# A graph network's carries, softmax scans, last sums and one product share placed anew

## The diff under test

Six edits: (1) `carries` is no phase of its own but runs in the phase `unpack`, on VectorE after `keep_s` is complete, and on TensorE. (2) It, and its counterpart for the first order, keeps `lead` and `trail` in `K.H` in the form that softmax wants, and softmax reads them there. (3) In layer two's weighted sums, GpSimd multiplies only 16 of the 32 features of the fourth head; ScalarE copies the other 16, turned, into PSUM (`turned`), and VectorE multiplies them from there. (4) `permute_ranked` does its first chunk ahead of the first one-hots of the ranks. (5) Half of the rows of layer four's products stay in SBUF (`HELD = 2`). (6) `last_sums` has three `acc` and three `row` buffers and two load buffers instead of four, two and four, and ScalarE works in another order.

```diff
@@ class Places, vector, and the new class Carries, vector @@
+        for x in (lead, trail):
+            st.did(v.tensor_scalar(x, x, 1.0, -NEG, ALU.subtract, ALU.mult))
         st.settle()
@@ carries() becomes a class; its steps on VectorE and TensorE stay as they were @@
+class Carries:
+    def __init__(self, ph, K, O):
+        self.K, self.O = K, O
+        spans = K.H[:].rearrange("p c d -> p (c d)")
+        self.lead, self.trail = spans[:, 0:EC], spans[:, EC:2 * EC]
...
@@ softmax_weights @@
-        lead, trail = ph.sb("lead", [P, EC]), ph.sb("trail", [P, EC])
+        spans = K.H[:].rearrange("p c d -> p (c d)")
+        lead, trail = spans[:, 0:EC], spans[:, EC:2 * EC]
...
-                st.step(v.tensor_tensor_scan(lead[:], keep, keep, 1.0, ALU.mult, ALU.mult))
-                st.step(v.tensor_tensor_scan(trail[:, EC - 2::-1], O.keep[:, :0:-1], O.keep[:, :0:-1], 1.0, ALU.mult, ALU.mult))
-                for x in (lead, trail):
-                    st.step(v.tensor_scalar(x[:], x[:], 1.0, -NEG, ALU.subtract, ALU.mult))
+                st.settle()
@@ weighted_sums @@
+        turned = [ph.ps(f"turned{k}", [P, D // 2, CH]) for k in range(2)] if W == HEADS else None
...
                         for h in range(W):
-                            g.tensor_tensor(acc[j][:, h * D:(h + 1) * D, 1:], inp[j][:, :, 0:D].rearrange("p c d -> p d c"),
-                                            ex[:, h, bass.ds(t * CH, CH)].unsqueeze(1).to_broadcast([P, D, CH]), ALU.mult).then_inc(s_terms, 1)
+                            d = D if h < HEADS - 1 else D // 2
+                            g.tensor_tensor(acc[j][:, h * D:h * D + d, 1:], inp[j][:, :, 0:d].rearrange("p c d -> p d c"),
+                                            ex[:, h, bass.ds(t * CH, CH)].unsqueeze(1).to_broadcast([P, d, CH]), ALU.mult).then_inc(s_terms, 1)
...
+                        if W == HEADS:
+                            v.wait_ge(s_tu, t + NBUF + 1)
+                            v.wait_ge(s_row[k], i * 2 + j // 2 + 1)
+                            st.did(v.tensor_tensor(acc[j][:, W * D - D // 2:W * D, 1:], turned[k][:],
+                                                   ex[:, W - 1, bass.ds(t * CH, CH)].unsqueeze(1).to_broadcast([P, D // 2, CH]), ALU.mult))
...
+                def turn_rows(i, j):
+                    k, t = j % 2, i * NBUF + j
+                    act.wait_ge(s_in[j], 16 * i + 16)
+                    act.nop(nofuse=True)
+                    act.wait_ge(s_acc, t + 2)
+                    act.nop(nofuse=True)
+                    act.copy(turned[k][:], inp[j][:, :, D // 2:D].rearrange("p c d -> p d c")).then_inc(s_tu, 1)
...
                     for j in range(NBUF):
                         wide_keep(i * NBUF + j + 1, (j + 1) % 2)
+                        if W == HEADS:
+                            turn_rows(*((i, j + 1) if j + 1 < NBUF else (i + 1, 0)))
                         turn_back(i, j)
@@ permute_ranked, VectorE @@
-                rk.vector_start(v)
...
+                chunk(0, 0, 0, W)
+                rk.vector_start(v)
+                rk.vector_turn(v, 0, 0, (0, 1))
+                turn(0, 1, (1, 0))
@@ first_sums, norm, second_product @@
+HELD = 2
-                            to = zs[m - 1][:, c0:c1] if m else res[:, bass.ds(i * W + c0, c1 - c0)]
+                            to = zs[m - HELD][:, c0:c1] if m >= HELD else res[:, bass.ds(i * (HELD * W) + m * W + c0, c1 - c0)]
...
-        zi = [ph.sb(f"zi{b}", [P, 3 * W]) for b in range(NZ)]
+        zi = [ph.sb(f"zi{b}", [P, (4 - HELD) * W]) for b in range(NZ)]
@@ last_sums @@
-    HB, NBUF = CB // 2, 4
+    HB, NBUF, NY, NR = CB // 2, 3, 2, 3
...
-                for n in range(NH):
-                    if n + 2 < NH:
-                        relu(n + 2)
-                    if n + 1 < NH:
-                        turn(n + 1)
-                    if n + 2 < NH:
-                        wide_keep(n + 2)
+                relu(2)
+                turn(1)
+                relu(3)
+                for n in range(NH - 2):
+                    wide_keep(n + 2)
+                    turn(n + 2)
+                    if n + 4 < NH:
+                        relu(n + 4)
```

More of the change, by code:

```diff
@@ L733, in __init__ @@
         self.first_i = sb(f"{name}_first_i", [P, 1], I32)
-def carries(nc, K, O):
-    with phase(nc, f"ca_{O.name}") as ph:
-        lead, trail = ph.sb("lead", [P, EC]), ph.sb("trail", [P, EC])
[L741 to L753, removed]
-                st.step(v.tensor_tensor_scan(trail[:, EC - 2::-1], O.keep[:, :0:-1], O.keep[:, :0:-1], 1.0, ALU.mult, ALU.mult))
[L755 to L781, removed]
@@ new lines, with vector, tensor @@
+class Carries:
[3 more added lines that the diff above has]
+        self.lead, self.trail = spans[:, 0:EC], spans[:, EC:2 * EC]
+        self.f, self.m, self.base, self.spare, self.r = (ph.sb(f"c_{x}", [P, 1]) for x in ("f", "m", "base", "spare", "r"))
+        self.wide = [ph.sb(f"c_wide{n}", [P, P]) for n in range(3)]
+        self.whole = ph.sb("c_whole", [P, P])
+        self.pt = [ph.ps(f"c_pt{n}", [P, P]) for n in range(3)]
+        self.s_own, self.s_wide, self.s_t = (ph.sem(f"c_{x}") for x in ("own", "wide", "t"))
+    def vector(self, v):
+        S, K, O = self, self.K, self.O
+        st = Steps(v, S.s_own)
+        lead, trail, whole, pt, f, m, base, spare, r = S.lead, S.trail, S.whole, S.pt, S.f, S.m, S.base, S.spare, S.r
+        st.did(v.memset(trail[:, EC - 1:EC], 1.0))
+        st.step(v.tensor_tensor_scan(lead[:], O.keep[:], O.keep[:], 1.0, ALU.mult, ALU.mult))
+        st.step(v.tensor_tensor_scan(trail[:, EC - 2::-1], O.keep[:, :0:-1], O.keep[:, :0:-1], 1.0, ALU.mult, ALU.mult))
+        for n, x in enumerate((lead[:, EC - 1:EC], trail[:, 0:1], O.keep[:, 0:1])):
+            v.tensor_copy(S.wide[n][:], x.to_broadcast([P, P])).then_inc(S.s_wide, 1)
+        st.step(v.tensor_reduce(f[:], lead[:], AX.X, ALU.add))
+        st.did(v.tensor_scalar(m[:], f[:], 0.5, None, ALU.is_gt))
+        st.did(v.tensor_scalar(base[:], K.pcol[:], float(EC), -1.0, ALU.mult, ALU.add))
+        st.step(v.tensor_scalar(spare[:], K.pcol[:], float(EP), None, ALU.add))
+        st.step(v.tensor_tensor(r[:], f[:], base[:], ALU.add))
+        st.step(v.tensor_tensor(r[:], r[:], spare[:], ALU.subtract))
+        st.step(v.tensor_tensor(r[:], r[:], m[:], ALU.mult))
+        st.step(v.tensor_tensor(r[:], r[:], spare[:], ALU.add))
+        st.did(v.tensor_copy(O.mend_i[:], r[:]))
+        v.wait_ge(S.s_t, 3)
+        st.did(v.tensor_copy(O.span[:], pt[0][:]))
+        st.did(v.tensor_copy(whole[:], pt[1][:]))
+        st.did(v.memset(O.joins[:, P - 1:P], 0.0))
+        st.step(v.tensor_copy(O.joins[:, 0:P - 1], pt[2][:, 1:P]))
+        st.step(v.tensor_tensor(whole[:], whole[:], O.joins[:], ALU.mult))
+        st.did(v.tensor_scalar(O.span_neg[:], O.span[:], 1.0, -NEG, ALU.subtract, ALU.mult))
+        st.did(v.tensor_scalar(O.back_neg[:], whole[:], 1.0, -NEG, ALU.subtract, ALU.mult))
+        st.did(v.tensor_scalar(O.join_neg[:], O.joins[:], 1.0, -NEG, ALU.subtract, ALU.mult))
+        for x in (lead, trail):
+            st.did(v.tensor_scalar(x, x, 1.0, -NEG, ALU.subtract, ALU.mult))
+        st.settle()
+    def tensor(self, pe):
+        S = self
+        for n in range(3):
+            pe.wait_ge(S.s_wide, n + 1)
+            pe.transpose(S.pt[n][:], S.wide[n][:], S.K.ident[:]).then_inc(S.s_t, 1)
@@ L991, in _ @@
                 wide_keep(0, 0)
+                if W == HEADS:
+                    turn_rows(0, 0)
                 with act.Fori(0, quads - 1) as i:
@@ L998, in _ @@
                         wide_keep((quads - 1) * NBUF + j + 1, (j + 1) % 2)
+                        if W == HEADS:
+                            turn_rows(quads - 1, j + 1)
                     turn_back(quads - 1, j)
@@ L1060, in turn @@
                     rk.vector_turn(v, i, k, to)
-                with v.Fori(0, pairs - 1) as i:
+                chunk(0, 0, 0, W)
+                rk.vector_start(v)
+                rk.vector_turn(v, 0, 0, (0, 1))
+                turn(0, 1, (1, 0))
+                with v.Fori(0, pairs - 2) as i:
                     st.loop(i, 2 * (W + 3))
                     rk.st.loop(i, 2)
[L1065 to L1068, removed]
+                    turn(i + 1, 0, (i + 1, 1))
+                    turn(i + 1, 1, (i + 2, 0))
+                st.end_loop(pairs - 2)
+                rk.st.end_loop(pairs - 2)
                 turn(pairs - 1, 0, (pairs - 1, 1))
@@ L1101, in unpack @@
             ph.sem(x) for x in ("own", "prev", "key", "put", "tab", "init", "first", "dst", "out"))
+        ca = Carries(ph, K, K.o_s)
         pairs = EC // CH // 2
@@ L1165, in _ @@
                 st.settle()
+                ca.vector(v)
+            @block.tensor
+            def _(pe):
+                ca.tensor(pe)
 MUL, MOUT, KH = 16, 8, 16
@@ L1663, in first_sums @@
         a = [ph.sb(f"a{k}", [P, SG, D]) for k in range(2)]
```

(62 more changed lines are left out.)

34 lines of the change are left out of this document (19 added, 15 removed).

## The program it belongs to

```python
x = x + L0(relu(layernorm(x)))   # attention over 200000 edges, 1 head
x = x + L1(relu(layernorm(x)))   # attention, 4 heads of 32 features
x = x + L2(relu(layernorm(x)))   # edge network, summed by dst
x = x + L3(relu(layernorm(x)))   # edge MLP with two batch norms, summed by src
# L1: e = leaky_relu(a_src[src] + a_dst[dst]); e = exp(e - segment_max(e)[src])
#     att = e / segment_sum(e)[src];  out = mean_h segment_sum(att * hp[h, dst])
# L3: h = relu(bn(ef @ W1 + b1)); h = relu(bn(h @ W2 + b2)); segment_sum(h, row)
```

## Where the time went without the edit

| | value |
|---|---|
| median of the runs | 10833.33 us |
| the profiled execution, its time | 10837.97 us |
| its span | 10836.3 us |
| GpSimd busy | 7845.8 us (72%) |
| VectorE busy | 6170.5 us (57%) |
| TensorE busy | 4343.2 us (40%) |
| ScalarE busy | 2784.5 us (26%) |
| indirect DMAs issued by GpSimd at four lines, 1568 each | 1652.8, 1520.9, 1490.5 and 1481.6 us |

### Its profile

The page is one execution under the profiler, slowest core; times in us unless marked ns, Lnnn a source line. Parts: engine busy times, 40 slices in busy tenths (PEclk is TensorE's granted clock), DMA queues, the critical chain, the costliest instruction groups (busy, mean ns, idle before and its releaser), DMA issues. The chain is left out here.

```text
span 10836.3 us, 100198 instructions
## 1 busy us (share of the span) xinstructions
PE 4343.2 (40%) x23880; PEld 2587.4 (24%) x23880; DVE 6170.5 (57%) x15269; ACT 2784.5 (26%) x5786; POOL 7845.8 (72%) x7564
## 2 busy tenths in 40 slices
PE   3556773001333333300012999999981111111142
PEld 3445552000222222200011333333320111111121
DVE  8998883062555555528853999999972111111154
ACT  0001220040111111104741666666650000000043
POOL 5777777766777777766977777777757777777726
PEclk9999999999999999999999999999995555555575
DMA  6724442151222222233641222222211111111154
GB/s 215 234 27 98 109 111 56 18 201 37 67 64 67 63 67 63 68 134 146 237 158 28 39 40 40 40 40 40 40 30 28 37 34 37 37 34 37 37 190 137
DMA packets 801867, 862.30 MB, mean 80 GB/s; under 512 B 570870, under 2 KB 683391, under 8 KB 788637
## 3 DMA queue, kind: packets, MB, share of 16 engines
q1 hardware_dynamic: 519498, 467.41, 14.3%
q0 software_dynamic: 231360, 145.15, 7.9%
q10 hardware_dynamic: 50802, 247.85, 6.2%
HBM read 472.16 MB, written 399.63 MB: 80 GB/s over the span
## 5 line engine op out<-in xcount | busy, mean ns | idle before, releaser
L611 POOL DMA_INDIRECT net_g_st<-tab,net_g_ix x1568 | 1652.8, 1054 | 522.1 <-issue 498.4
L1084 POOL DMA_INDIRECT perm<-pm_buf,pm_ix x1568 | 1520.9, 970 | 526.9 <-issue 496.4
L611 POOL DMA_INDIRECT sort_g_st<-table_rows,sort_g_ix x1568 | 1490.5, 951 | 507.2 <-issue 504.0
L611 POOL DMA_INDIRECT z_g_st<-tabB,z_g_ix x1568 | 1481.6, 945 | 513.5 <-issue 499.9
L1324 DVE TENSOR_TENSOR net_pr<-net_pp,net_hk 128x1024 f32<-128x1024 f32 x1176 | 1411.4, 1213 | 190.1 <-PE net_pp L1430 119.8
L1721 DVE TENSOR_TENSOR_SCAN z_a<-keep_s,z_a 128x28 f32<-128x28 f32 x1760 | 317.9, 259 | 1602.7 <-DMA z_a<-fill_s 1602.4
L558 PE MATMUL pm_rk_look<-pm_rk_run_sb,pm_rk_oh_hi_t 98*128 98x128 f32 x1568 | 571.2, 488 | 1182.4 <-DVE pm_rk_before L515 1167.1
L1745 PE MATMUL z_pz<-ident,z_g_st 128*128 128x128 f32 x784 | 233.5, 397 | 1805.6 <-DMA z_g_st<-tabB,z_g_ix 1805.6
L1430 PE MATMUL net_pp<-net_fT,wall 32*128 32x512 f32 x4704 | 898.7, 644 | 28.4 <-DVE net_pr L1324 26.4
L1439 PE MATMUL net_py<-net_pr,sel 128*32 128x512 f32 x4704 | 765.2, 613 | 0.7 <-ACT net_o L1580 0.7
L558 PEld LDWEIGHTS pm_rk_look<-pm_rk_run_sb,pm_rk_oh_hi_t 98*128 98x128 f32 x1568 | 411.2, 323 | 1263.0 <-DVE pm_rk_before L515 1261.4
(11 more groups left out here) (450 smaller groups left out, 11724.9 us busy)
## 6 DMA issues: line engine op xcount, KB each, us to landing
rowsS<-ws_row SPq DMA_DIRECT2D x56, 1848.0 KB
fill_d<-sort_zero ACTq DMA_DIRECT2D x73, 784.0 KB
sort_rk_krow<-key_rows ACTq DMA_DIRECT2D x56, 896.0 KB
pm_rk_krow<-key_rows ACTq DMA_DIRECT2D x56, 896.0 KB
fill_s<-sort_zero ACTq DMA_DIRECT2D x38, 784.0 KB
unpack_in<-perm SPq DMA_DIRECT2D x8, 3724.0 KB
ws_in<-perm SPq DMA_DIRECT2D x56, 532.0 KB, 7.3
pm_in<-fill_d SPq DMA_DIRECT2D x56, 504.0 KB
```

Source lines behind the costliest of these rows:

```text
L611: g.indirect_dma_start(S.st[k][:, j, :], None, S.table, bass.IndirectOffsetOnAxis(ap=S.ix[k][:, j:j + 1], axis=0)).then_inc(S.s_rows[k], 16)
L1084: g.indirect_dma_start(out, bass.IndirectOffsetOnAxis(ap=ix[k][:, j:j + 1], axis=0), buf[k][:, j, :], None).then_inc(s_put[k], 16)
```

## On the chip

The kernel needs nearly the same time, 0.47% less.

The changed kernel takes 10779.84 us (median of 5 runs, 10775.89 to 10789.57) where the kernel before takes 10832.79 us (10826.17 to 10834.07) beside it: a ratio of 0.9953, interval 0.9938 to 0.9967, 53 us. A second set of five runs of the same two kernels gave 10774.93 against 10826.97 us, again 0.9953 (0.9939 to 0.9966). It is faster, by half of the 101 us that were forecast, and the median lies above the range.

The account below looks back on a forecast made before the run. Each phase ends in a barrier and its slowest engine sets the time. The gains 60 + 13 + 5 + 18 + 2 + 3 = 101 us gave 10732 us, 8 times in 10 between 10700 and 10775.

Parts of the forecast that it names:

- VectorE's slack shrinks to 1.76 - 0.68 = 1.08 us ... 56 x 1.08 = 60 us: Layer two's weighted sums: VectorE's wait per stage, less its new multiply, becomes the bound; 60 us gained over 56 stages.
- 0.6 was estimated: Layer two's weighted sums: ScalarE's extra copy takes an estimated 0.6 us and fits in its 2.85 us wait a stage.
- 12.8 us goes: Carries: they ran alone from 4856.26 to 4869.08; beside the unpacking they hide behind GpSimd's scatters, saving 12.8 us.
- the kept scans give nothing in layer two's softmax: Layer two's softmax: no gain, since the first scan still waited 0.47 us for its fill rows after the removed work.
- the 5 us in the first layer's: First layer's softmax: the load is a quarter as wide, so the kept scans save perhaps 5 us.
- activating two blocks ahead: Last sums: gives back half of VectorE's 36.3 us of waiting over 28 blocks, nearly all for transposes: 18 us.
- the shorter lead of the loads: Last sums: this and having only three buffers keep the rest of VectorE's 36.3 us wait, beyond the 18 us regained.
- The small terms: Starting the ranks after the first chunk, 2 us; narrower loads and stores around the second product, 3 us.
- the one large term: Layer two's weighted sums: 60 us of the 101 us forecast, from moving half a product off GpSimd.
- the phases bound by gathers not move: Phases bound by gathers: no change in time.

## Afterwards

### Why the prediction was half right

**The cause of the gain.** The change makes the kernel 53 us faster, of 101 us forecast. GpSimd set layer two's weighted sums, and taking half of one product of four off it made them 26.6 us shorter (766.8 to 740.2 us). With the old weighted sums put back alone they took 766.7 us. That is the largest part of the 53 us. The carries beside the unpacking gave 6.4 us, the scans of `keep` that softmax now finds ready 5.5 us in the first layer, the last sums 8.8 us, the earlier first chunk of the permutation 5.8 us and the second product 8.5 us. Of these only the weighted sums and the carries were also put back alone; the others are read from the phases of the two profiles. That makes 61.6 us in the profiled pair. The rest, nearly all of it in the phases bound by indirect DMAs, took 13.1 us of it back in that pair, which leaves 48.5 us. Nearly all of that is drift: GpSimd was busy with its indirect DMAs for 11.8 us longer in that profile than before (6157.6 against 6145.8 us), and in a second profile of the same changed kernel, whose span is 65.2 us below that of the kernel before, for only 0.9 us longer (6146.7).

**The step that failed: "VectorE's slack shrinks to 1.76 - 0.68 = 1.08 us ... 56 x 1.08 = 60 us".** The prediction took VectorE's mean wait of a stage, 1.76 us, as its slack, took its new multiply off, and called the rest the gain of each of 56 stages. The term measured 26.6 us instead of 60. The mechanism held: VectorE became the bound. With its multiply left out the phase fell by another 25.5 us, and with ScalarE's new copy cut from 0.97 to 0.22 us it stayed at 740.4 us. Even without VectorE's multiply the phase was only 52.1 us shorter than before, so 60 us was out of reach. The size was wrong in two places.

- The slack was read too large. The 79.4 us of waiting over 45 stages also held the 13.87 us of the first stage, in which the pipeline fills; the other 44 waited 1.49 us each. With the old weighted sums put back it was 1.49 us again.
- A cost of VectorE that had been hidden came out. Between the last scan of a stage and its next instruction it stands still for some 0.4 to 0.7 us, put down to its own last scan. While it waited for GpSimd there anyway, that cost nothing; once it is the bound, it is paid in each stage. It isn't a wait for ScalarE's new copy, as it stayed the same with that copy cut to 0.22 us, and it didn't come with the multiply, as VectorE still stood idle behind its own last scan with the multiply left out. What VectorE does in it, no run shows.

VectorE's timeline of the kernel before, where the weighted sums of layer two begin:

```profile
4982.91 0.39 DVE L964 TENSOR_TENSOR ws_acc<-ws_acc,ws_keep 128x132 f32<-128x132 f32 x1 [13.87 <-POOL ws_acc L947]
...
4993.08 0.40 DVE L964 TENSOR_TENSOR ws_acc<-ws_acc,ws_keep 128x132 f32<-128x132 f32 x1 [1.47 <-POOL ws_acc L947]
```

The timeline of the changed kernel, all engines, over one stage:

```profile
5203.77 6.95 ACT L1010 COPY ws_row<-ws_acc 128x3696 f32<-128x3696 f32 x1 [0.93 <-DVEq L985]
5203.91 8.88 POOL L954 TENSOR_TENSOR ws_acc<-ws_in,l_vals 128x896 f32<-128x896 f32 x4 [0.60 <-DVEq L985]
5204.41 0.62 DVE L975 TENSOR_TENSOR ws_acc<-ws_turned,l_vals 128x448 f32<-128x448 f32 x1 [0.73 <-DVE ws_acc L983]
5204.95 0.40 DVE L979 TENSOR_TENSOR ws_acc<-ws_acc,ws_keep 128x132 f32<-128x132 f32 x1
5205.38 8.28 DVE L983 TENSOR_TENSOR_SCAN ws_acc<-ws_keep,ws_acc 128x957 f32<-128x957 f32 x4
5210.62 0.92 ACT L994 COPY ws_keep<-keep_s 128x924 f32 x1
...
5211.49 0.94 ACT L1003 COPY ws_turned<-ws_in 128x448 f32<-128x448 f32 x1
...
5213.84 6.94 ACT L1010 COPY ws_row<-ws_acc 128x3696 f32<-128x3696 f32 x1 [1.41 <-DVEq L985]
5213.89 8.88 POOL L954 TENSOR_TENSOR ws_acc<-ws_in,l_vals 128x896 f32<-128x896 f32 x4 [0.88 <-DVEq L985]
5214.09 0.62 DVE L975 TENSOR_TENSOR ws_acc<-ws_turned,l_vals 128x448 f32<-128x448 f32 x1 [0.43 <-DVE ws_acc L983]
```

VectorE goes from 5204.41 to 5214.09 us, 9.68 us: the multiply and the carry start 0.54 us apart, the carry and the first scan 0.43, four scans take 8.28, and 0.43 us are idle before the next multiply (0.73 us where the loop turns). GpSimd starts the next products at 5213.89, after waiting 0.88 us for VectorE's buffer; before, it never waited. The sum with steady numbers is 1.49 of slack, less 0.54 for the multiply, less 17.9 us / 35 = 0.51 for the gap: 0.44 us a stage, or 25 us over 56, where 26.6 were measured. The traces bear it out: from carry to carry a stage took 10.20 us in the mean before and 9.75 us after (9.68, and 9.98 where the loop turns). My sum had left the gap out, and it alone is worth 56 x 0.51 = 29 us; the slack read too large is worth 15 us, and the multiply, which cost 0.54 us and not 0.68, gives 8 us back. ScalarE's copy took 0.97 us where 0.6 was estimated, which cost nothing.

**Carries: "12.8 us goes", as they would hide behind GpSimd's scatters.** They went from the path, but they don't hide for free: the two phases together became 6.4 us shorter. VectorE's two scans and two scalings stretched three of GpSimd's scatters from 0.97 to 4.03, 3.15 and 1.94 us, 6.2 us in all, and the unpacking grew from 137.9 us (4718.3 to 4856.3) to 144.4. With the carries in their own phase again the unpacking took 138.0 us. The Trainium skill has a rule for the scans (SBUF — State Buffer, Who interferes with whom): a VectorE instruction with two SBUF inputs contends with a GpSimd instruction that reads SBUF. The trace agrees, 4.03 and 3.15 us instead of 0.97. That the kept scans give nothing in layer two's softmax was right (99.8 and 99.5 us), and so were the 5 us in the first layer's (5.5).

**Last sums: activating two blocks ahead "should give back half, 18 us".** They gave 8.8 us. The forecast did name the shorter lead of the loads, but sized it too small. SyncE sends a load off behind the store of the block before, which waits for GpSimd's turning copy, and with two load buffers that is too late: ScalarE waited 30.7 us for loads, where in the kernel before, with four load buffers, the wait was 5.3 us:

```profile
L2019 ACT ACTIVATE res_z<-res_z,coef 128x896 f32<-128x896 f32 x14 | 15.8, 1131 | 5.3 <-DMA r_yi<-yrows 5.3
```

With the load moved ahead of that store, and nothing else, the wait was 3.1 us and the scans of the last sums took 132.5 instead of 149.1 us. So the changes to the last sums together (the order of ScalarE's work, the third row buffer, the half of the rows that needs no load) were worth more than I gave them, and the place of one load in a queue hid two thirds of that: 8 of 157.0 - 132.5 = 24.5 us came through. Which of them gave how much, no run tells.

**The small terms** were too small. The first scatter of the permutation came 13.4 us after the phase's start instead of 19.2, 5.8 us earlier (forecast 2). The second product gained 8.5 us with its norm (forecast 3): ScalarE's wait of 13.6 us for the rows that it activates is gone, VectorE's first result came 16.7 us after the product's start, before 20.1, and its results then took 99.0 us, before 102.6. No run puts this edit back alone.

**The range.** Its upper end, 10775 us, took the one large term as nearly certain, though that term was a difference of two near numbers, one read from a mean that included the start of the phase, the other from an instruction of another phase. With 26.6 for it, and the rest as forecast, the sum would have been 10766 us, inside the range. The other terms missed too, but their errors partly cancel, which is luck: carries and last sums brought 15.8 us less than forecast, the two small terms 9.3 us and the first softmax 0.5 us more. The measured parts, 61.6 us, would give 10772 us. The forecast had the phases bound by gathers not move, and 8 us lie between these 10772 us and the median of 10780; as far as the two profiles show, that is their drift. The second five runs had their median at 10775 us, at the upper end of the range.

### What to carry to other kernels

When work is moved from the bounding engine to a second one, the gain is at most what the second one really has free in the steady state. Read it stage by stage from the timeline and not from a total that holds the filling of the pipeline, and count against it also the pauses of the second engine that its waiting had covered.

Work that is put beside another phase is free only if the engines don't hold each other up: look at the durations of the instructions beside it. And when buffers are taken away, look at what the load queues behind, for the order of a load and a store in one queue can cost more than the buffer.

### What the runs showed of the hardware

- GpSimd's indirect DMAs that write rows out of SBUF were held up while VectorE scanned from SBUF: each ended 0.77 to 0.78 us after the scan (4.03 and 3.15 us instead of 0.97). VectorE's comparison of 1567 elements did the same (2.19 us), and so did two scalings (1.94 us). During layer two's scans, which take `keep` from PSUM, GpSimd's products took 2533 to 2569 ns without VectorE's multiply from PSUM and 2545 ns with it, so the multiply doesn't hold them up visibly.
- ScalarE's copy of 448 elements that turns them from rows of 38 in SBUF took 0.97 us, and its turning copy of 3696 took 6.95 us; its straight copy of 924 took 0.95 us. Over the whole instruction that is 2.2, 1.9 and 1.0 ns an element.
- In the profiled execution with the old weighted sums the granted clock of TensorE was 0.5 to 0.6 in the first 22 of 40 slices, the lower level of 1.2 GHz for most of it, where the other profiles show 0.9 or more; it rose where the edge network's matmuls begin to keep TensorE busy for nine tenths. That execution took 10792.93 us, and the six others of that kernel, at 0.887 to 0.889 over the span, 10789.58 to 10797.1 us. TensorE's recorded busy time in the first 2200 us was 1028.2 us at a clock of 0.52 and 1027.8 us at 1.00 in the changed kernel's profile. So the recorded clock went along with no longer time and no longer matmuls there, and these runs don't tell whether the phases would wait for a slower TensorE.
